# The spread of the reciprocals ahead of the next group's last shifts, the scaling ahead of the last maxima, and the first quad's low queries ahead of the normalisation

### What does this kernel compute?

```python
def _L0_xattn_ref(query_input, source_input, bias, wq, wk, wv, wo):
    q = jnp.einsum('bfd,dnh->bfnh', query_input, wq)      # 16 heads of 32
    k = jnp.einsum('btd,dnh->btnh', source_input, wk)
    v = jnp.einsum('btd,dnh->btnh', source_input, wv)
    q = q * HEAD_DIM ** (-0.5)
    logits = jnp.einsum('btnh,bfnh->bnft', k, q) + bias
    weights = jax.nn.softmax(logits, axis=-1)
    attn = jnp.einsum('bnft,btnh->bfnh', weights, v)
    return jnp.einsum('bfnh,nhd->bfd', attn, wo)
...
    x = x + _L0_xattn_ref(_layernorm(x, axis=-1), ctx_1024, mask_Bx1xSxS2_ff0, ...)
    x = x + _L0_ffn_ref(_layernorm(x, axis=-1), ...)
    x = x + _L1_xattn_ref(_layernorm(x, axis=-1), ctx_1024, ctx_1024, ...)
    x = x + _L1_ffn_ref(_layernorm(x, axis=-1), ...)
```

### What does the change do?

On TensorE `spread_sums(g)` moves from behind `shifts(n, bn_, 3)` to in front of it. On VectorE, at the end of a group, the first maximum of quad 3 moves from ahead of the four scalings of the values to behind them, together with the other four. At the start of a group the low queries and maxima of quad 0 move ahead of the normalisation of group nn. No instruction is added or removed.

```diff
@@ TensorE, body @@
                 values(g, b, 3)
                 if more:
                     queries(n, 3)
+                spread_sums(g)
+                if more:
                     shifts(n, bn_, 3)
-                spread_sums(g)
                 project(g, (0, 1))
                 if more:
                     turn_max(n)
@@ VectorE, body @@
                 if nn is not None:
                     stats(nn)
+                if more:
+                    low_queries(n, 0)
+                    maxima(n, 0)
+                if nn is not None:
                     normalise(nn)
                 if more:
-                    for q in range(3):
+                    for q in (1, 2):
                         low_queries(n, q)
                         maxima(n, q)
                 dve.wait_ge(sem("pv_done"), at(ATT, "pv_done", G, QUADS + 2))
...
                 if more:
                     low_queries(n, 3)
-                    maxima(n, 3, (0,))
                 for q in range(QUADS):
                     dve.wait_ge(sem("spread"), at(ATT, "spread", G, q + 1))
                     dve.tensor_tensor(attnT[:, q, :], attnT[:, q, :], bank[6 + q % 2][:], ALU.mult)\
                         .then_inc(sem("a_at"), 1)
                 if more:
-                    maxima(n, 3, (1, 2, 3, 4))
+                    maxima(n, 3)
                     join_maxima(n)
```

### Where does the old version spend its time?

How to read it: one execution, slowest core, us unless ns; L and a number is a source line. 1 busy time by engine, 2 the same in 40 slices (tenths; PEclk the granted TensorE clock), 3 DMA queues, 4 the chain that set the end, 5 groups by cost and what they waited for, 6 DMA issues and landing times.

```text
span 2147.6 us, 25115 instructions
## 1 busy us (share of the span) xinstructions
PE 1886.0 (88%) x6814; PEld 920.4 (43%) x6815; DVE 1248.0 (58%) x2669; ACT 739.0 (34%) x1406; POOL 627.5 (29%) x588
## 2 busy tenths in 40 slices
PE   5699999899997669999997689999999996779997
PEld 3344444444442424444444344444444443534443
DVE  5656666765661689999987535444544234634433
ACT  3153344334333755555453232233222321311110
POOL 2043334324324116666666211011101001511111
PEclk8799999999998669999999889999999998589999
DMA  5100100100000893000001000000000004532220
GB/s 164 36 30 7 36 29 6 36 17 1 15 10 1 271 378 116 0 0 0 0 0 44 0 1 1 1 0 1 1 0 0 1 0 180 199 97 76 79 80 32
DMA packets 57211, 104.51 MB, mean 49 GB/s; under 512 B 14382, under 2 KB 18478, under 8 KB 55216
## 3 DMA queue, kind: packets, MB, share of 16 engines
q1 hardware_dynamic: 51456, 86.75, 12.3%
q0 software_dynamic: 5680, 16.85, 2.0%
HBM read 51.60 MB, written 53.82 MB: 49 GB/s over the span
## 4 chain that ended last, share of the span: by engine, by line
PE 64%; DVE 13%; issue 11%; POOL 6%; ACT 4%; DMA 0%; DVEq 0%; ACTq 0%; POOLq 0%; SPq 0%
PE bank L520 9%; PE bank L626 8%; PE bank L1512 6%; PE bank L1528 4%; DVE mtmp L829 3%; PE bank L1087 3%; PE bank L598 3%; PE bank L603 3%; PE bank L601 2%; PE bank L567 2%; PE bank L604 2%; PE bank L1105 2%; PE bank L1071 2%; PE bank L537 2%; PE bank L573 1%
## 5 line engine op out<-in xcount | busy, mean ns | idle before, releaser
L520 PE MATMUL bank<-xnT,wq 128*128 128x512 f32 x512 | 249.5, 622 | 4.3 <-ACT xnT L690 1.5
L338 POOL TENSOR_TENSOR probs<-probs,mk_a 128x512 f32<-128x512 f32 x128 | 162.7, 1298 | 266.3 <-ACT probs L712 266.2
L626 PE MATMUL bank<-wo,attnT 128*128 128x512 f32 x512 | 226.2, 595 | 0.0
L360 POOL TENSOR_TENSOR rcl<-rc,rch 128x256 fp32r<-128x256 f32 x32 | 23.3, 728 | 435.4 <-ACT rch L774 435.4
L520 PEld LDWEIGHTS bank<-xnT,wq 128*128 128x128 f32 x512 | 93.8, 195 | 120.8 <-issue 114.2
L626 PEld LDWEIGHTS bank<-wo,attnT 128*128 128x128 f32 x512 | 97.1, 192 | 110.9 <-issue 105.7
L1512 PE MATMUL bank<-w_in,mxT 128*128 x312 | 142.6, 600 | 2.2 <-DVE mxT L1578 2.2
L712 ACT ACTIVATE probs<-bank 128x512 f32<-128x512 f32 x160 | 88.3, 596 | 135.3 <-PE bank L573 100.4
L714 ACT ACTIVATE probs<-bank 128x512 f32<-128x512 f32 x160 | 87.7, 597 | 131.2 <-PE bank L573 104.1
L1245 DVE MATCH_REPLACE8 Wk<-m,Wk 128x512 f32<-128x512 f32 x192 | 128.4, 677 | 0.0
L534 PE MATMUL bank<-kh,qh 128*128 128x512 f32 x256 | 87.5, 453 | 45.3 <-DVE ql L805 26.8
(11 more groups left out here) (247 smaller groups left out, 3620.9 us busy)
## 6 DMA issues: line engine op xcount, KB each, us to landing
sorted_tokens<-pad_row SPq DMA_DIRECT2D x3, 8514.0 KB, 49.0
x_res<-sorted_tokens SPq DMA_DIRECT2D x39, 258.0 KB, 2.7
sorted_tokens<-pad_row SPq DMA_DIRECT2D x1, 8772.0 KB, 57.5
x_res<-in_x SPq DMA_DIRECT2D x8, 1024.0 KB, 5.6
w_in<-in_w_in SPq DMA_DIRECT2D x8, 1024.0 KB, 15.0
w_down<-in_w_down SPq DMA_DIRECT2D x8, 512.0 KB, 15.2
mk_t<-in_mask SPq DMA_DIRECT2D x8, 308.0 KB, 3.0
wk<-in_wk SPq DMA_DIRECT2D x2, 1024.0 KB, 8.3
```

The costliest lines, as they stand in the source:

```text
L338: pool.tensor_tensor(pr[:, u % 10, :], pr[:, u % 10, :], (mk_a if j < 4 else mk_b)[:], ALU.add)\
L520: mm = pe.matmul(qm(u)[:], wq[:, c, P * q:P * q + P], xnT[:, c, :], start=(c == 0), stop=(c == C - 1), skip_group_check=True)
L626: mm = pe.matmul(out_bank(t)[:], attnT[:, q, P * t:P * t + P], wo[:, q, :], start=(q == 0), stop=(q == QUADS - 1))
```

### What were the times without the change?

| what | us |
|---|---|
| median of 3 runs | 2146.01 (2145.92 to 2149.24) |
| the profiled execution's own time | 2149.79 |
| its span | 2147.6 |
| PE busy in the span | 1886.0 (88%) |
| DVE busy in the span | 1248.0 (58%) |
| window 155 to 660 (first attention layer): PE / DVE busy | 467.06 / 308.97 of 505, granted clock 0.95 |
| window 1340 to 1790 (second attention layer): PE / DVE busy | 432.92 / 187.28 of 450, granted clock 0.99 |
| PE idle before L534 (shifts) for DVE `ql`, 0 to 700 | 23.5, 10 times, longest 6.2 |
| PE idle before L534 for ACT `qh`, 0 to 700 | 9.2, 11 times, longest 0.9 |
| PE idle before L545 for DVE `mx_rows`, 0 to 700 | 8.9, 8 times, longest 6.5 |
| PE idle before L617 (spread) for POOL `rcl`, 0 to 700 | 4.7, once |
| DVE idle before `xn` (L798) for POOL `rs`, 100 to 700 | 31.3, 6 times, longest 12.3 |

### What happened to the run time?

Run time stayed within half a per cent, down by 0.24%.

The changed kernel takes 2139.98 us (median of 13 runs, 2135.27 to 2141.89) against 2145.64 us (13 runs, 2140.44 to 2149.53): a ratio of 0.9976, 95% interval 0.9967 to 0.9985. It is faster by 5.7 us, where 2152 us was forecast. The profiled execution took 2141.53 us, its span is 2139.4 us.

What follows compares the result with a forecast made beforehand. TensorE's order is fixed, so time was taken to come from what it waits for. The terms -29 + 20 + 15 gave +6 us, so 2152 us, range 2136 to 2164.

Steps and rivals of the forecast that it cites:

- The prediction's own way to the other side: Gaps before the spread: the clock stays up over them, kernel faster at 2137 us; faster by over 0.2% had chance 0.26.
- low queries ahead of the normalisation: First layer, group start: TensorE's waits for the low queries of the first quad go, about 29 us to win.
- longer waits around the moved spread: Group ends, both layers: TensorE idles longer before the spread and the projection starts later, together 20 us lost.
- the clock that falls in the new gap: Before the spread: clock probably drops, about 1.7 us a time in most of fourteen groups, 12 to 24 us more.
- each wait of 3.49 us costs 6.2 us: First layer, first shift to next quad's scores: 12.9 us where the second layer takes 6.62, so 6.2 us lost.
- idles of 0.9 us are not followed by slow matmuls: TensorE's clock: slow matmuls followed an idle of 2.08 us, but not idles of 0.9 us.
- the projection starts 1.3 us later in the second layer: Second-layer group ends: last shift waits for a maximum behind four scalings, +1.3 us in each of seven groups.
- the forecast 1.5 us: First-layer group ends: idle before the spread is 2.7 us, costing 1.5 us after the end wait that goes.
- The slow stretch that the prediction named: Matmuls behind an idle of 2.08 us: slow at 1.39 us against 1.07.

### Why was the prediction wrong?

The prediction was that the kernel would become 6 us slower (2152 us, range 2136 to 2164, 0.54 for slower); it became 5.7 us faster. The measured 2139.98 us lies in the range, on the side that was given 0.26. The three mechanisms in the sum were those forecast. What failed is the sizes of the three terms, which all missed the same way: the gain was put too low, the longer waits and the clock too high. No one of these misses turns the sign alone (from +6, the largest takes 4.9); together they make 12.4 us. The prediction's own way to the other side, the clock staying up and 2137 us, came near the measured time by luck, as the clock did fall in ten of fourteen groups.

| term | forecast, us | measured, us | from |
|---|---|---|---|
| low queries ahead of the normalisation | -29 | -33.9 | that part alone, 2112.42 against 2146.31 |
| longer waits around the moved spread | +20 | +17.3 | changed kernel with extra matmuls in the gap (2129.76) less the low queries alone (2112.42) |
| the clock that falls in the new gap | +15 | +10.2 | changed kernel (2139.98) less the same with the extra matmuls |
| sum | +6 | -6.4 | against 2146.31; against the 2145.64 of the main runs it is -5.7 |

**The main cause of the outcome.** The change is two opposite changes. Putting the low queries and maxima of the first quad ahead of the normalisation takes away waits of 3.49 us (four groups) and 2.34 us (one) in the first layer, and alone it makes the kernel 33.9 us faster. Moving the spread of the reciprocals ahead of the last shifts, with the scalings ahead of the last maxima, makes TensorE idle 2.66 us (first layer) or 1.89 us (second) in each of 14 groups for the low part of the reciprocals, which has to come from VectorE, ScalarE and GpSimd; alone it costs 22.7 us, on top of the first part 27.6. The 5.7 us are what is left, and with the first part alone the kernel took 2112.42 us.

**The gain.** The low queries waited for no input: in the kernel before the high part was there at 422.74 (422.05 + 0.69), and VectorE came to the low queries 3.8 us later, behind the normalisation (timelines of ACT and DVE):

```profile
422.05 0.69 ACT L697 ACTIVATE qh<-bank,zero 128x512 fp32r<-128x512 f32 x1
...
426.56 0.74 DVE L805 SCALAR_TENSOR_TENSOR ql<-bank,zero,qh 128x512 fp32r<-128x512 f32 x1
```

That each wait of 3.49 us costs 6.2 us held: two first-layer periods with nothing else in them became 6.25 and 6.16 us shorter. Part of that is slow clock: with TensorE kept busy through the wait, the kernel before lost its slow stretches and 11.1 us (12 expected), the wait being as long as ever. The term of 29 us was too small, and the trace shows by what. The six periods in the first layer gained 30.7 us, because the kernel before also dropped its clock at the end of groups, as in this PE timeline of it, where only an idle of 0.89 us came just before:

```profile
315.02 1.58 PE L534 MATMUL bank<-kh,qh 128*128 128x512 f32 x4 [0.89 <-ACT qh L697]
...
317.20 0.70 PE L617 MATMUL bank<-rch,spread 128*128 128x512 f32 x1
...
317.20:320.83 3.63, 3.63 (x10) 2.31 (x10) 2.00 (x4) 0.00 (x0) 0.00 (x0) 0.53 0.00 0
```

The window's granted clock is 0.53. Three of seven groups did that before, two of them within the six periods, and one of seven with the low queries first. The prediction said that idles of 0.9 us are not followed by slow matmuls; three groups of the same kernel show otherwise. The first group, ahead of the six periods, gained another 3.2 us (77.40 against 74.21): 1.0 at its end in this way, about 0.6 for the short wait for its low queries, and 1.5 because the clock rose sooner behind a wait of 6.5 us that both kernels have, which the change does not touch. The kernel before varies by 9 us from run to run (2140.44 to 2149.53), so a few us of the 33.9 can be chance.

**The waits.** The step that the projection starts 1.3 us later in the second layer was right: from the end of the queries it went from 5.3 to 6.6 us, and the six periods grew by 1.4 us each (429.89 with the gap filled, 421.62 without the move). In the first layer the forecast 1.5 us was too much: it was 1.0 us a group (435.73 against 429.65, or 1.2 without the one slow end in the 429.65).

**The clock.** The step was that the new gap drops the clock in most of the fourteen groups at 1.7 us a time, 12 to 24 us with 15 in the sum; 10.2 were measured. The number of falls was right: ten of fourteen (seven in the first layer, three in the second), where 15 us are about nine. The price was not. The slow stretch that the prediction named, values matmuls behind an idle of 2.08 us, does cost that much: in the kernel before it takes 5.49 us (679.48 + 1.02 - 675.01), and at full clock, in the kernel before with extra matmuls in its waits for the low queries, 3.84 us (662.53 + 1.02 - 659.71). PE timelines, the stretch at full clock and then the last line of the slow one:

```profile
659.71 1.07 PE L602 MATMUL bank<-probs,va 128*32 128x512 f32 x8 [2.08 <-ACT probs L730]
...
662.53 1.02 PE L608 MATMUL bank<-probs,one_b 128*128 128x512 f32 x2
```

```profile
679.48 1.02 PE L604 MATMUL bank<-probs,one_b 128*128 128x512 f32 x2
```

But there TensorE runs back to back. In the spread a fall costs 0.7 to 1.6 us from spread to projection, 1.0 us in the mean of the first layer (5.73 against 4.73 us in the group at 452.04), because there TensorE at full clock waits anyway, 0.31 us for a scaling and 0.45 us for the first maximum, and slow matmuls use up that time. Over the ten groups this adds up to 9.2 us, close to the 10.2 us that filling the gap gave back.

### What carries over to other kernels?

A change that reorders several engines should be split before it is judged: here one half was worth 34 us and the other cost 23 to 28, and only the small difference showed. Move work to the front of a queue only if what it waits for is there: the low queries had their input 3.8 us before VectorE came to them, behind the normalisation, while the spread was pulled in front of shifts that had covered its wait. When a clock that has fallen is priced, take the price from a stretch with the same waits in it.

### What did the runs show of the hardware?

- Equal idles do not always have equal results. After 2.66 us ahead of the spread the matmuls turned slow in seven of seven groups of the changed kernel and in six of seven with the spread moved alone; after 1.89 us in three of seven and in one of seven; after 0.8 or 0.9 us ahead of the last shifts in three of seven first-layer groups of the kernel before, in one of seven with the low queries first, in none with the wait filled. The one group that kept its clock over 2.66 us, with the spread moved alone, goes from spread to projection in 4.73 us (PE):

```profile
628.68 0.50 PE L617 MATMUL bank<-rch,spread 128*128 128x512 f32 x1 [2.66 <-POOL rcl L360]
...
633.41 7.08 PE L626 MATMUL bank<-wo,attnT 128*128 128x512 f32 x16
```

  The Trainium skill's page "TensorE: Matmul & The Clock Gate", section "What's actually happening", says that the activity is judged in windows that run freely of the kernel; that would make it depend on where the gap falls, which no run here tested.
- Matmuls of no use bought 10.2 us in one kernel and 11.1 us in another, without a shorter wait.
- The normalisation itself became shorter by being moved. Before, its four instructions took 5.86 us while GpSimd was adding masks; in the changed kernel the same four take 2.93 us, from 417.50, and GpSimd, after an idle of 3.60 us, starts adding masks again only at 418.88. In the second layer, where there are no masks, they take 1.91 us. These are the DVE row and a POOL row of before and, from the changed kernel, its POOL row (start, us, line):

```profile
420.77 5.86 DVE L798 TENSOR_SCALAR xn<-x_res,mv,rs 128x512 f32 x4 [3.82 <-POOL rs L325]
...
420.71 2.70 POOL L338 TENSOR_TENSOR probs<-probs,mk_a 128x512 f32<-128x512 f32 x2 [0.30 <-ACT probs L712]
```

```profile
418.88 2.68 POOL L338 TENSOR_TENSOR probs<-probs,mk_a 128x512 f32<-128x512 f32 x2 [3.60 <-ACT probs L713]
```

  The Trainium skill's page "SBUF — State Buffer", section "SBUF: two separate sides", says that VectorE and GpSimd share a pair of ports, which VectorE takes in a 2-port mode or with two inputs in SBUF, and that one of them holds it for a whole instruction; the three durations agree with it, and no run here isolates it.
